# An attention kernel: GpSimd's running sum starts on another condition, and the softmax denominators are formed by four 32-column products

## What was changed

The first GpSimd addition of a tile waited until VectorE had finished all its sums of the tile before; it now waits until VectorE has read `sum_pool`. Each head's denominators were one product of a 64-column block of ones with 512 columns of sums; they are now two products, each of a 32-column block of ones with 256 columns of sums, so that the four products of a tile write four groups of 32 partitions and 256 PSUM columns. The copy behind them takes 256 columns, and four small transfers spread it in place of two. The last tile's denominators in the third stage are changed alike.

```diff
+DEN = TILE // 2
                     pe.wait_ge(dve_added, sum_ready[n, t])
                     ring_free(now, before)
                     denom = ring[:, ring_banks["denom", t][0], :]
-                    for h in range(2):
-                        last = nc.tensor.matmul(denom[head(h), :], consts["ones"][:, 0:D],
-                                                sum_dve[t % 2][:, h, :], start=True, stop=True)
+                    for c in range(4):
+                        h, half = divmod(c, 2)
+                        cols = slice(half * DEN, (half + 1) * DEN)
+                        last = nc.tensor.matmul(denom[c * P // 4:(c + 1) * P // 4, 0:DEN], consts["ones"][:, 0:P // 4],
+                                                sum_dve[t % 2][:, h, cols], start=True, stop=True)
                     last.then_inc(denom_made, 1)
...
-                    denom = ring[:, ring_banks["denom", t][0], :]
+                    denom = ring[:, ring_banks["denom", t][0], 0:DEN]
                     nc.scalar.copy(den_row[:], denom).then_inc(den_copied, 1)
...
-                    for h in range(2):
-                        sp.dma_start(den_spread[:, h, :], den_row[h * D:h * D + 1, :].rearrange(
+                    for c in range(4):
+                        h, half = divmod(c, 2)
+                        sp.dma_start(den_spread[half * D:(half + 1) * D, h, :], den_row[c * P // 4:c * P // 4 + 1, :].rearrange(
                             "o (p i) -> o p i", i=NB)).then_inc(den_moved, 16)
...
                             if j == 1:
 
-                                pool.wait_ge(dve_added, sum_ready[n, t - 1])
+                                if (n, t) > (0, 1):
+                                    pool.wait_ge(dve_added, sum_pool_read[(n, t - 1) if t > 1 else (n - 1, TI - 1)])
                                 first = probs[(s - 1) % PR][:]
```

More of the change, by code:

```diff
@@ L974, in copy_denominators @@
                     act.wait_ge(denom_made, n * TI + t + 1)
-                    act.wait_ge(den_moved, (n * TI + t) * 32 + 1)
-                    denom = ring[:, ring_banks["denom", t][0], :]
+                    act.wait_ge(den_moved, (n * TI + t) * 64 + 1)
+                    denom = ring[:, ring_banks["denom", t][0], 0:DEN]
                     nc.scalar.copy(den_row[:], denom).then_inc(den_copied, 1)
@@ L1072, in reciprocals @@
                 def reciprocals(n, t):
-                    dve.wait_ge(den_moved, (n * TI + t + 1) * 32 + 1)
+                    dve.wait_ge(den_moved, (n * TI + t + 1) * 64 + 1)
                     nc.vector.reciprocal(recip_spread[:], den_spread[:]).then_inc(inverted, 1)
@@ L1210, in project_and_ffn @@
         last_t = tiles // 2 - 1
-        last_denom = y[1][:, 0:2, :].rearrange("p n c -> p (n c)")
+        last_denom = y[1][:, 0, 0:DEN]
         with nc.Block() as block:
@@ L1248, in finish_last_o @@
                     sp.wait_ge(tail["den_copied"], o_tiles + 1)
-                    for h in range(2):
-                        sp.dma_start(tail["den_spread"][:, h, :], tail["den_row"][h * P // 2:h * P // 2 + 1, :].rearrange(
-                            "o (p i) -> o p i", i=NB)).then_inc(tail["den_moved"], 16)
+                    for c in range(4):
+                        h, half = divmod(c, 2)
+                        sp.dma_start(tail["den_spread"][half * P // 2:(half + 1) * P // 2, h, :],
+                                     tail["den_row"][c * P // 4:c * P // 4 + 1, :].rearrange("o (p i) -> o p i", i=NB)
+                                     ).then_inc(tail["den_moved"], 16)
                     sp.wait_ge(tail["inverted"], o_tiles)
@@ L1338, in _ @@
                 pe.wait_ge(tail["dve_added"], tail["dve_ops"])
[L1339 to L1342, removed]
+                for c in range(4):
+                    h, half = divmod(c, 2)
+                    cols = slice(half * DEN, (half + 1) * DEN)
+                    last = nc.tensor.matmul(last_denom[c * P // 4:(c + 1) * P // 4, :], consts["ones"][:, 0:P // 4],
+                                            tail["sum_dve"][last_t % 2][:, h, cols], start=True, stop=True)
                 last.then_inc(tail["denom_made"], 1)
@@ L1378, in _ @@
                 act.wait_ge(tail["denom_made"], o_tiles)
-                act.wait_ge(tail["den_moved"], (o_tiles - 1) * 32 + 1)
+                act.wait_ge(tail["den_moved"], (o_tiles - 1) * 64 + 1)
                 nc.scalar.copy(tail["den_row"][:], last_denom).then_inc(tail["den_copied"], 1)
@@ L1448, in _ @@
                 norm(0, 0, 1)
-                dve.wait_ge(tail["den_moved"], o_tiles * 32 + 1)
+                dve.wait_ge(tail["den_moved"], o_tiles * 64 + 1)
                 nc.vector.reciprocal(tail["recip_spread"][:], tail["den_spread"][:]).then_inc(tail["inverted"], 1)
@@ L1515, in attend @@
                 "recip": sb("recip", [P, TILE]),
-                "den_row": sb("den_row", [P, TILE]),
+                "den_row": sb("den_row", [P, DEN]),
                 "den_spread": sb("den_spread", [P, 2, NB]),
```

## What the kernel has to compute

```python
def _L0_attn_ref(inputs, W_qkv, W_out):        # b, l, H, D = 2, 2048, 16, 64
    q, k, v = jnp.split(inputs @ W_qkv, 3, axis=-1)
    score = jnp.einsum('bihd,bjhd->bijh', q, k) / D ** 0.5
    mask = jnp.tril(jnp.ones((l, l)))[None, :, :, None]
    wmat = jax.nn.softmax(score * mask + 1e+30 * (mask - 1.0), axis=2)
    out = jnp.einsum('bijh,bjhd->bihd', wmat, v).reshape(b, l, H * D)
    return out @ W_out
...
x = x + _L0_attn_ref(_layernorm(x), W_qkv, W_out)
x = x + _L0_ffn_ref(_layernorm(x), ...)        # h @ W.T + b + h @ (up_aux @ lora_up @ lora_down @ down_aux).T
```

## Baseline

| | before |
|---|---|
| time, median of 3 runs (lowest to highest) | 1911.34 us (1908.52 to 1912.63) |
| time of the profiled execution | 1910.15 us |
| its span in the trace | 1908.1 us |
| TensorE matmuls, busy | 1833.8 us (96%) |
| VectorE, busy | 1272.3 us (67%) |
| GpSimd, busy | 972.8 us (51%) |
| ScalarE, busy | 806.7 us (42%) |
| mean granted TensorE clock | 0.991 |

### Its profile

How to read it: one execution, slowest core, us unless ns; L and a number is a source line. 1 busy time by engine, 2 the same in 40 slices (tenths; PEclk the granted TensorE clock), 3 DMA queues, 4 the chain that set the end, 5 groups by cost and what they waited for, 6 DMA issues and landing times. The chain is left out here.

```text
span 1908.1 us, 34290 instructions
## 1 busy us (share of the span) xinstructions
PE 1833.8 (96%) x13464; PEld 1128.0 (59%) x13464; DVE 1272.3 (67%) x2123; ACT 806.7 (42%) x982; POOL 972.8 (51%) x532
## 2 busy tenths in 40 slices
PE   7999998999999999999999999999999999998998
PEld 5877776555555555555555555555555555554897
DVE  5364652868676767676776767686777676747565
ACT  3222123454545454545454454545454545454221
POOL 1011000666675858575665666666758585746211
PEclk9999998999999999999999999999999999998999
DMA  5646445212121212222121312121212121023551
GB/s 204 223 179 232 164 157 210 68 35 78 41 73 46 72 46 68 62 58 67 46 74 51 80 45 79 40 74 46 67 46 73 46 68 51 24 73 102 177 192 56
DMA packets 150782, 171.33 MB, mean 90 GB/s; under 512 B 44618, under 2 KB 91744, under 8 KB 150624
## 3 DMA queue, kind: packets, MB, share of 16 engines
q1 hardware_dynamic: 150624, 169.15, 28.0%
HBM read 97.02 MB, written 71.57 MB: 88 GB/s over the span
## 5 line engine op out<-in xcount | busy, mean ns | idle before, releaser
L1017 DVE TENSOR_REDUCE f_part_max<-b_ring 128x1 f32<-128x512 f32 (+3 forms) x1200 | 675.3, 604 | 317.5 <-PE b_ring L850 213.5
L948 ACT ACTIVATE b_probs<-b_scores 128x1024 f32<-128x1024 f32 (+3 forms) x640 | 567.4, 898 | 615.5 <-PE b_scores L822 357.9
L1123 POOL TENSOR_TENSOR b_sum_pool<-b_sum_pool,b_probs 128x1024 f32<-128x1024 f32 x237 | 569.2, 2402 | 32.1 <-POOL b_sum_pool L1123 0.5
L1123 POOL TENSOR_TENSOR b_sum_pool<-b_probs 128x1024 f32<-128x1024 f32 x48 | 115.7, 2411 | 324.8 <-DVE g_sum_dve L1049 308.7
L822 PE MATMUL b_scores<-f_split 64*128 64x512 f32 (+2 forms) x1920 | 269.5, 383 | 9.1 <-ACT b_probs L948 7.3
L822 PE MATMUL b_scores<-b_split 64*128 64x512 f32 (+2 forms) x1920 | 268.0, 381 | 3.3 <-ACT b_probs L948 3.1
L886 PE MATMUL b_o_acc<-b_probs,f_v_in 128*64 128x512 f32 (+3 forms) x1280 | 270.5, 544 | 0.0
L886 PE MATMUL b_o_acc<-b_probs,b_v_in 128*64 128x512 f32 (+3 forms) x1280 | 269.0, 541 | 0.7 <-ACT b_probs L948 0.7
L1049 DVE TENSOR_TENSOR g_sum_dve<-g_sum_dve,b_probs 128x768 f32<-128x768 f32 (+3 forms) x243 | 229.5, 944 | 34.1 <-ACT b_probs L948 26.1
L822 PEld LDWEIGHTS b_scores<-b_split 64*128 64x128 f32 x1920 | 165.6, 185 | 51.0 <-issue 20.4
L822 PEld LDWEIGHTS b_scores<-f_split 64*128 64x128 f32 x1920 | 168.2, 187 | 46.0 <-issue 19.4
(11 more groups left out here) (135 smaller groups left out, 2288.5 us busy)
## 6 DMA issues: line engine op xcount, KB each, us to landing
f_raw<-k_t SPq DMA_DIRECT2D x32, 512.0 KB, 4.8
f_raw<-q_t SPq DMA_DIRECT2D x32, 512.0 KB, 5.6
g_recip<-r_t SPq DMA_DIRECT2D x128, 128.0 KB, 3.0
o_t<-g_o_norm SPq DMA_DIRECT2D x64, 256.0 KB, 2.0
q_t<-a_stage_a SPq DMA_DIRECT2D x32, 256.0 KB, 2.4
q_t<-a_stage_d SPq DMA_DIRECT2D x32, 256.0 KB, 2.0
k_t<-a_stage_a SPq DMA_DIRECT2D x32, 256.0 KB, 2.0
k_t<-a_stage_d SPq DMA_DIRECT2D x32, 256.0 KB, 2.0
```

The lines of the kernel that those rows point to most:

```text
L948: nc.scalar.activation(probs[s % PR][:, :, off:], scores[s % 2][:, :, off:], ACT.Exp, scale=scale).then_inc(exp_done, 1)
L1017: nc.vector.tensor_reduce(part_max[:, h, ib, c:c + 1], rowwise[h][:, 0:width], AX.X, ALU.max).then_inc(chunk_reduced, 1)
L1123: nc.gpsimd.tensor_tensor(sum_pool[:], first, probs[s % PR][:], ALU.add).then_inc(pool_added, 1)
```

## A guess before measuring

The prediction took TensorE to set the pace in the attention. From 1911 us it took 27 for the denominators, added 3 for new waits and took 1 for GpSimd's earlier start: 1886 us, 8 times in 10 between 1880 and 1908.

## On the chip

New time over old: 1.0084, so slower.

| | before | after |
|---|---|---|
| time, median of 4 runs (lowest to highest) | 1910.89 us (1908.52 to 1912.63) | 1925.85 us (1924.74 to 1930.75) |
| span of the profiled execution | 1908.1 us | 1924.5 us |
| TensorE matmuls, busy | 1833.8 us | 1824.6 us |
| VectorE, busy | 1272.3 us | 1333.7 us |
| GpSimd, busy | 972.8 us | 968.9 us |

The changed kernel is slower: the ratio is 1.0084, with a 95% interval of 1.0063 to 1.0105, or 15 us.

The account below looks back on a forecast made before the run.

Parts of the forecast that it names:

- TensorE sets the pace: In the attention: TensorE bounds the time, its largest wait 22.3 us in 1250, so work taken from it shortens the kernel.
- The denominators' hold: TensorE at each tile's denominators: held 0.95 us before, estimated 0.52 us with four 32-column products side by side.
- The two slots: Denominator products on TensorE: two slots of about 0.43 us become two of about 0.21 us, with 0.1 us around them.
- 27 us are saved: Denominators on TensorE: 0.43 us less a tile, 27 us over the 63 tiles of the attention.
- 3 us for new waits at the diagonals: At the diagonals, where VectorE already delays TensorE: new waits take back 3 us.
- VectorE's idle 1.87 us: Right behind the denominators TensorE feeds VectorE nothing for 1.87 us, so the earlier rough scores should find VectorE free.
- GpSimd's earlier start is worth 1 us: GpSimd's sums in the attention: an earlier start ends part of 282.1 us idle, saving 1 us, in the last item.
- The 1.8 us read for ScalarE's wait: ScalarE's total wait for GpSimd's sums, 1.8 us, given as the sign that almost nobody waits for them.
- the case against: Four column groups don't run at once, nothing saved; GpSimd slows VectorE's diagonal sums 0.1 us a tile; about 1918 us; slower 0.08.
- The shorter copy and the four small transfers: Behind the denominator products: claimed to lie off the path, with no time counted for them.

## Looking back

### Why the prediction was wrong

The prediction said 1886 us and faster; the change takes 1925.85 us, slower than the 1910.89 us before.

The main cause: GpSimd's first sum of a tile, an instruction of 1024 columns and 2.4 us, used to wait until VectorE had finished the sums of the tile before. Started earlier it overlaps the last of those sums, and VectorE's instruction, which also takes two inputs from SBUF, makes no progress until GpSimd's has ended. The 64 sums of 256 columns grew from 0.42 to 1.47 us on average. VectorE's row maxima come behind them in its order, so TensorE's wait for those maxima rose from 22.3 to 45.3 us between 400 and 1650 us. With the early start alone in the kernel before, the time rose by 26.5 us, to 1935.85. With all of the change, but GpSimd's first two sums of a tile cut into instructions of half the length, the 256-column sums fell to 0.69 us and the time to 1886.31 us.

Step by step:

- *TensorE sets the pace; work taken from it shortens the kernel.* True of the attention as a whole, where TensorE's largest wait was 22.3 us. But that wait lies at the diagonals, the very place where both halves of the change act.
- *The denominators' hold falls from 0.95 to 0.52 us a tile, since four column groups run at once.* It fell to 0.57. The two slots and the idea behind them were right, the saving 0.38 us and not 0.43. The Trainium skill, in TensorE: Matmul & The Clock Gate, section Part 3: Packing small matmuls, has matmuls at different tile positions of the array run at the same time, with some 4 ns between their starts. The trace agrees that they overlap, eight records of about 400 ns within 0.64 us; the starts within a group of four are 6 to 7 ns apart here.
- *So 27 us are saved, less 3 us for new waits at the diagonals.* With the products alone the kernel gained 13.4 us. The 0.38 us came through, but for 0.1, only at tiles 3 and 0 (0.29 and 0.31 us); at tiles 1 and 2, where TensorE already waited for VectorE, 0.14 and 0.09 us did. I had read VectorE's idle 1.87 us right behind the denominators as room, but the waits stand a diagonal later, where VectorE has its own sums beside the row maxima. So 10.6 us of a saving of 24 us were lost, where 3 us had been taken off 27: the term for the waits was more than 7 us too small, and the saving before it 3 us too large. That the waits took all of the 10.6 us is read from the traces; no run removed them.
- *GpSimd's earlier start is worth 1 us, since almost nobody waits for its sums.* This is the step that failed: it asked who waits for GpSimd's results, and not what else runs while GpSimd runs. The earlier start alone cost 26.5 us. Its gain, counted as 1 us in the last item, was larger too: from the last value product to the end of the span the kernel took 157.0 us before and 151.3 with the earlier start alone, since GpSimd's last sum no longer runs into VectorE's last ones, for which the third stage waits. The 1.8 us read for ScalarE's wait stopped at 1750 us; over the whole span it is 4.1 us, with the longest, 2.3 us, right there.
- *In the case against: GpSimd's additions slow VectorE's by 0.1 us a tile.* The right pair of instructions, at a tenth of its size: 1.05 us each. I had taken the overlap for a small slowing; it is a wait for the rest of an instruction.
- *The shorter copy and the four small transfers are off the path.* As far as the traces show they were: no wait of TensorE in the attention is put down to them. GpSimd's wait for the reciprocals that they bring was 24.6 us in the kernel before and 21.0 us with the products alone. In the changed kernel it was 74.1 us, but with the earlier start alone, and two transfers, it was 73.2: the growth isn't due to the transfers.

The early start isn't bad in itself. With the products and the first two sums cut in two the kernel took 1886.31 us, against 1901.64 us with the same cut sums and the old wait. (That this is the predicted time is chance: it is another kernel.) Why it helps there is read from the traces and wasn't tested by itself: GpSimd is done earlier, and VectorE's sums of 1024 columns take 1500 ns on average where they took 1815 with the old wait, which shows mostly at tile 2 (27.46 us a stretch against 28.29).

### What to carry to other kernels

Before GpSimd's work is moved to an earlier time, look at what VectorE does at that time: an engine whose results nobody waits for can still cost time by what it holds up. A wait that looks too strict may be all that keeps two such instructions apart; if it is loosened, keep the instruction that starts first short. And a saving on the busiest engine came through best in the stretches where that engine wasn't already waiting for another: 0.29 and 0.31 of 0.38 us a tile there, 0.14 and 0.09 elsewhere.

### What the runs showed of the hardware that was not expected

A VectorE sum with both inputs in SBUF stands still for the rest of a GpSimd sum that started first. In the changed kernel a 512-column sum (0.68 us alone) began at 893.99 us, beside a GpSimd sum from 893.92 us. VectorE, then GpSimd:

```profile
893.99 2.85 DVE L1053 TENSOR_TENSOR g_sum_dve<-g_sum_dve,b_probs 128x512 f32<-128x512 f32 x1
```

```profile
893.92 2.37 POOL L1128 TENSOR_TENSOR b_sum_pool<-b_probs 128x1024 f32<-128x1024 f32 x1 [2.92 <-ACT b_probs L952]
```

GpSimd ends at 896.29, VectorE at 896.84, 0.55 us later. Of the 64 sums of 256 columns in this kernel, 18 met no GpSimd instruction and took 0.42 or 0.43 us; the other 46 began while a GpSimd sum ran, took 1.41 to 2.40 us, and each ended 0.28 or 0.29 us after that GpSimd sum, however late they had begun. So each ends its own length less 0.12 to 0.14 us behind GpSimd's end, which is a full stop and not a share of a rate. The Trainium skill says this in SBUF — State Buffer, section SBUF: two separate sides: the port pair that GpSimd and VectorE share is "an exclusive lock, not a bandwidth split", taken by whichever starts first and held for its whole instruction, by VectorE among others with two SBUF inputs. The traces agree.

A stop of TensorE can cost more than the idle time recorded for it. From the rough scores at 1008.79 us to the denominators at 1012.16 us TensorE took 3.37 us in the kernel before; the same work after, from 1019.62 to 1023.81 us, took 4.19 us. That is 0.82 us more, with 0.46 us recorded as a wait. The ends of matmuls are modelled in this trace, so the start times are the ones to go by.

TensorE's clock differed behind its stop between two stages. In the kernel before, TensorE stood idle for 5.54 us ahead of the third stage; in the 6 us behind that its granted clock was 0.50, the lower of its two levels (1.2 GHz), with 28 records of products, and in the next 6 us it was 1.00. In the changed kernel TensorE stood idle for 3.14 us there, and the 6 us behind had a granted clock of 1.00 and 50 records. With the products alone it was 5.49 us idle and a clock of 0.61, with the earlier start alone 2.67 us and 1.00. So part of what the earlier start gives back is clock.
